# Local attention mask: products in tiles of 32 array rows by 32 columns

### What is the reference?

```python
def local_gqa_attn(x, wq, wk, wv, wo):
    ...
    i = jnp.arange(x.shape[1])
    diff = i[:, None] - i[None, :]
    mask = (diff >= 0) & (diff < WIN)        # WIN = 32
    return merge_heads(sdpa(q, k, v, mask)) @ wo

x = x + global_latent_attn(rmsnorm(x, norm1_w), ...)   # causal
x = x + local_gqa_attn(rmsnorm(x, norm2_w), ...)
...
x = x + _layernorm(_L0_attn_ref(_layernorm(x), ...))
x = x + _layernorm(_L0_ffn_ref(_layernorm(x), ...))
```

### What does the change do?

The table `band` is stored in four slices of 32 keys, repeated in all four groups of 32 partitions. A mask product then uses 32 array rows and 32 columns, with the rows of its own head, in place of all 128 rows. Their number and their columns stay. The planner's duration for a local unit and its first tile shape change with it, and so the order that it builds can change. The score products wait for queries and keys at the first unit of a block alone, for the weights in the first local block alone, and the P times V products wait for the projection at their first unit alone.

```diff
-ROWS, COLS, WHOLE = range(3)
+ROWS, COLS, WHOLE, TILED = range(4)
...
-        return (COLS, ROWS) if k[1] == L else (ROWS, ROWS)
+        return (TILED, ROWS) if k[1] == L else (ROWS, ROWS)
...
-            whole = 0.01 + waves / 2400 + (0 if g else 0.11 + 4 * wide / 2400)
-            part = whole if g else 0.12 + 3 * wide / 2400
+            whole = 0.01 + waves / 2400 + (0 if g else 0.17 + wide / 2400)
+            part = whole
...
-        band = sb("band", [P, 2 * P + 2 * WIN], BF16)
+        band = sb("band", [P, 4, 2 * P + 2 * WIN], BF16)
...
-                pe.wait_ge(qT_in[a], turned(a, b))
-                pe.wait_ge(kT_in[a], 16 * (b + 1))
-                if a == L:
-                    pe.wait_ge(wf_in, 16 * 14)
+                if g == 0 and pr == 0 and half != 1:
+                    pe.wait_ge(qT_in[a], turned(a, b))
+                    pe.wait_ge(kT_in[a], 16 * (b + 1))
+                    if a == L and b == 0:
+                        pe.wait_ge(wf_in, 16 * 14)
...
+                        rows = slice(32 * m, 32 * m + 32)
                         for k in range(4):
-                            pe.matmul(psum[32 * k:32 * k + 32, at[m] + lo:at[m] + hi], identb[:, 32 * k:32 * k + 32],
-                                      band[:, lo:hi], start=True, stop=False, skip_group_check=True)
+                            pe.matmul(psum[32 * k:32 * k + 32, at[m] + lo:at[m] + hi], identb[rows, rows], band[rows, k, lo:hi],
+                                      start=True, stop=False, tile_position=(32 * m, 32 * k), skip_group_check=True)
...
-                pe.matmul(psum[:, 512 * i:512 * i + 2 * P + 2 * WIN], identb[:], band[:], start=True, stop=True, skip_group_check=True)
+                pe.matmul(psum[:, 512 * i:512 * i + 2 * P + 2 * WIN], identb[:], band[:, 0, :], start=True, stop=True, skip_group_check=True)
...
                 if begin:
                     take(pe, s)
+                    wait_freed(pe, ("proj", a, b))
                 o = bank(s)
-                wait_freed(pe, ("proj", a, b))
...
+    band = np.ascontiguousarray(np.tile(band.reshape(4, 32, -1).transpose(1, 0, 2), (4, 1, 1)))
```

### What did one profiled run look like?

How to read it: one execution, slowest core, us unless ns; L and a number is a source line. 1 busy time by engine, 2 the same in 40 slices (tenths; PEclk the granted TensorE clock), 3 DMA queues, 4 the chain that set the end, 5 groups by cost and what they waited for, 6 DMA issues and landing times.

```text
span 490.0 us, 16203 instructions
## 1 busy us (share of the span) xinstructions
PE 434.9 (89%) x6323; PEld 247.6 (51%) x6323; DVE 342.8 (70%) x944; ACT 335.8 (69%) x442; POOL 198.9 (41%) x482
## 2 busy tenths in 40 slices
PE   0417688899999999999998999999999999999998
PEld 0204244444654546457444464466554457667775
DVE  1799998775175764968787269728764757978866
ACT  0125489989789899976989957998889784051010
POOL 4567657787058751620438021512212501612101
PEclk9999599999999999999999999999999999999999
DMA  7531152022103420020003200100000200110000
GB/s 193 146 44 44 43 82 62 1 57 59 22 3 44 45 46 3 3 51 7 3 13 44 46 3 7 44 11 1 8 7 2 46 12 3 33 25 1 11 1 13
DMA packets 47530, 15.81 MB, mean 32 GB/s; under 512 B 40536, under 2 KB 46816, under 8 KB 47456
## 3 DMA queue, kind: packets, MB, share of 16 engines
q1 hardware_dynamic: 44032, 12.10, 13.0%
q10 hardware_dynamic: 3424, 2.68, 1.9%
HBM read 4.15 MB, written 1.05 MB: 11 GB/s over the span
## 4 chain that ended last, share of the span: by engine, by line
PE 52%; DVE 17%; POOL 11%; issue 8%; ACT 8%; DMA 2%; SPq 1%; ACTq 0%; DVEq 0%; POOLq 0%
PE psum L1140 17%; ACT prob L978 8%; PE psum L1111 7%; PE psum L1120 6%; PE psum L1247 5%; PE psum L1236 5%; PE psum L1105 3%; DVE qe_g L1470 2%; PE psum L1206 2%; DVE early L1376 1%; PE psum L1153 1%; DVE early L1372 1%; PE psum L1171 1%; DVE qe_g L1467 1%; PE psum L1224 1%
## 5 line engine op out<-in xcount | busy, mean ns | idle before, releaser
L978 ACT ACTIVATE prob<-psum 128x1024 f32<-128x1024 f32 (+3 forms) x352 | 300.5, 941 | 67.6 <-PE psum L1111 67.0
L1140 PE MATMUL psum<-prob,V 128*32 128x256 f32 (+3 forms) x3040 | 167.6, 350 | 10.0 <-POOL prob L912 5.0
L1140 PEld LDWEIGHTS psum<-prob,V 128*32 128x32 f32 x3040 | 81.6, 110 | 63.1 <-issue 33.9
L1111 PE MATMUL psum<-qT,kT 32*128 32x256 f16 (+3 forms) x1520 | 91.8, 255 | 23.0 <-DMA qT<-qe_g 11.0
L1111 PEld LDWEIGHTS psum<-qT,kT 32*128 32x128 f16 x1520 | 33.2, 92 | 90.0 <-issue 75.3
L912 POOL TENSOR_SCALAR_AFFINE_SELECT prob<-prob 128x512 f32<-128x512 f32 x64 | 43.2, 693 | 38.9 <-ACT prob L978 38.3
L1120 PE MATMUL psum<-band,identb 128*128 128x320 bf16 x279 | 39.8, 299 | 0.0
L930 POOL TENSOR_SCALAR frs<-fmv 128x1 f32<-128x1 f32 x16 | 3.2, 201 | 77.4 <-DVE fmv L1615 77.2
L1120 PEld LDWEIGHTS psum<-band,identb 128*128 128x128 bf16 x279 | 26.9, 98 | 10.3 <-DVE X L1489 0.2
L1247 PE MATMUL psum<-t2T,h1p 128*128 128x512 f16 x128 | 30.3, 380 | 0.0
L1236 PE MATMUL psum<-early,t1T 128*128 128x256 f16 x256 | 30.1, 273 | 0.0
(11 more groups left out here) (213 smaller groups left out, 632.1 us busy)
## 6 DMA issues: line engine op xcount, KB each, us to landing
X<-in_L_attn_hidden_dram SPq DMA_DIRECT2D x8, 128.0 KB, 5.8
early<-in_L_ffn_expert_w_dram ACTq DMA_DIRECT2D x1, 1024.0 KB, 7.0
out_dram<-X SPq DMA_DIRECT2D x16, 64.0 KB, 1.5
rope<-in_rope_dram SPq DMA_DIRECT2D x1, 256.0 KB, 3.6
early<-in_L_ffn_shared_w_dram ACTq DMA_DIRECT2D x2, 128.0 KB, 9.3
qT<-qe_l SPq DMA_TRANSPOSE x16, 2.4
kT<-ke_g SPq DMA_TRANSPOSE x8, 3.0
qT<-qe_g SPq DMA_TRANSPOSE x8, 2.7
```

The source lines that it names most:

```text
L978: act.activation(d, src, ACT.Exp, scale=float(HD) ** -0.5 * QSCALE ** -2).then_inc(exp_done, 1)
L1111: ins = pe.matmul(psum[:, at[m] + c:at[m] + c + w], kT[a][rows, t % kept[a], g, :], query_rows(a, b, g, rows, q, w), start=(a == G and k = ...
L1140: ins = pe.matmul(o[32 * m:32 * m + 32, at + q:at + q + w], V[a][:, t % kept[a], V_AT[g]:V_AT[g] + 32], prob[:, n % NP, m, c:c + w], start ...
```

### How fast was the old version?

| | before |
|---|---|
| median of 3 runs | 493.1 us (492.89 to 494.01) |
| the profiled execution's own time | 491.7 us |
| its span in the profile | 490.0 us |
| TensorE matmul busy | 434.9 us (89%) |
| TensorE weight load busy | 247.6 us (51%) |
| VectorE busy | 342.8 us (70%) |
| ScalarE busy | 335.8 us (69%) |
| GpSimd busy | 198.9 us (41%) |
| mask products (L1105) | 512, 25.5 us busy; 448 of them from 119 to 419 us |
| chain that ended last | PE 52%, DVE 17%, POOL 11%, issue 8%, ACT 8% |

### What happened to the run time?

| | before | after |
|---|---|---|
| median of 4 runs each, same chip | 493.56 us (492.89 to 494.58) | 556.57 us (555.03 to 560.12) |
| the profiled execution's own time | 491.7 us | 555.03 us |
| its span in the profile | 490.0 us | 553.3 us |
| mean granted TensorE clock over the span | 0.990 | 0.938 |
| TensorE matmul busy | 434.9 us | 480.6 us |

The account below looks back on a forecast made before the run. TensorE was taken to set the pace from 119 us. Cheaper mask products save 6 to 13 us of it; with growing waits and an extra shape switch, 5 to 6 us return, giving 487.5 us, range 480 to 496.

Parts of the forecast that it names:

- The direct gain: Mask products of local units: four heads side by side save 6 to 13 us of TensorE over 32 units.
- the extra switch of tile shape: After each P times V product: one more switch of tile shape counts against the saving; no size given.
- I take 5 to 6 us: Whole kernel: of 6 to 13 us saved on TensorE, 5 to 6 us return, as waits for exponentials grow.
- the way to the other side: Planner's order, pulls unchanged: a changed order may lose more than masks give, ending near 497 us; chance of slower 0.24.
- the feed-forward tail: End of the kernel: may starve under a changed order; part of the slower case near 497 us.
- the starving of ScalarE: ScalarE may starve under a changed order; part of the slower case near 497 us, chance of slower 0.24.
- The moved waits: Waits dropped from repeated units: they cost at most some issue time.
- The larger table: First 20 us: 0.24 MB more to load, where the first scores wait for the transposed queries anyway.

Follow-up runs that it names:

- a price of 0.15: Changed kernel with the fixed part of a local unit's duration in the planner at 0.15 in place of 0.17 us: 522.39 us, ratio 1.0577.
- the first shape put back: Changed kernel with the planner's first tile shape of a local unit put back, the new lower duration kept: 512.31 us, ratio 1.0361.

### Why was the prediction wrong?

Forecast were 487.5 us (480 to 496), 5 to 6 us faster. Measured were 556.57 us against 493.56 us, ratio 1.1276: 63 us slower. The main cause is the order in which the planner puts the steps, not anything that the chip does with the new mask products. With the planner's two numbers for a local unit put back and the new mask products kept, the kernel took 489.6 us, 4.2 us faster than the 493.83 us of the kernel before beside it. With the planner's new numbers alone in the kernel before, old mask products and all, it took 557.64 us.

**The direct gain: right in kind and in sum, not in its parts.** The prediction took the mask products of a whole unit from 0.54 to 0.35 us or less, and those of a half unit from 0.39 to 0.18 us. The 0.54 us was read from a chain that starts the group where the products before it end, which is after the group's own start. By the timeline of the old order, from a group's start to that of the next, a whole unit's 16 products of 320 columns went from 0.66 to 0.29 us and a half unit's 8 from 0.39 to 0.26 us. So a whole unit gives 0.37 us and not 0.19, and each half 0.13 us and not 0.21. Against them stands the extra switch of tile shape, which the prediction named and gave no size: behind P times V products a mask group now starts 0.11 us later. Some 20 of the 45 mask groups of the old order stand there, an estimate of 2 us. TensorE's busy time for all 512 mask products fell from 25.5 to 16.0 us. That is 9.5 us, inside the 6 to 13 us forecast, in part by luck, as the errors in the two sizes run against each other. 4.2 us came back as time, against the 5 to 6 us taken.

By the Trainium skill, page "TensorE: Matmul & The Clock Gate", section "Measured speedup vs the span model", tiles that run together take the duration of one matmul and about 4 ns for each further one. With the 304 ns that the trace has for one small mask product at full clock, that is an estimate of 0.36 us for 16 and 0.33 us for 8 products; the trace agrees, with 0.36 and 0.33 us from the first start to the last end. Half the products take nearly the time of all 16, which is why a unit made in halves gains little. The new order makes more of them: 12 groups of 16 mask products and 40 of 8, in place of 19 and 26.

**"I take 5 to 6 us": the step that failed.** It held the order of work fixed and subtracted. The order was not fixed: the price and the first tile shape are inputs of the planner, and the diff changed both. The prediction did name this as the way to the other side, with the feed-forward tail as the place, but sized it at 497 us and at a chance of 0.24 with a bound of 496 us. It had no row for that size. What it had was a list of 112 pulls, given to a tenth, that the diff left as they were; it said so, and took the new order to be nearly as good as the old one. The runs show how far that was off: five sets of inputs for the same work gave 489.6, 512.3, 519.7, 522.4 and 556.6 us, and 0.02 us in one price moved the kernel by 34 us.

**Where the 63 us went.** Span before and after is 490.0 and 553.3 us. Idle products are 26.0 us of the difference, all other matmuls 19.7 us (414.9 against 395.1 us, although the mask products among them fell by 5.8 us), and TensorE idle time 17.6 us (72.7 against 55.1 us).

The larger part, 40.2 us, lies behind the last exponential. In the new order four and a half blocks' second expert products were done by then, before the change six. A block's feed-forward steps wait for each other, so with no attention beside them TensorE has little to do: of the 91.9 us of the tail 55.58 us are idle products. Two pulls that put the feed-forward steps of block 2 ahead of global attention of later blocks gave 519.65 us, and the tail fell from 91.9 to 54.7 us. No run left the idle products out, so whether they themselves hold up work in the tail is open.

The room for these steps is in stretches with attention almost alone, which run at ScalarE's pace, here in the kernel after, from its windows (columns PE, PEld, DVE, ACT, POOL, then the clock):

```profile
262.00:279.00 17.00, 14.18 (x222) 6.59 (x218) 6.44 (x17) 16.34 (x21) 8.55 (x21) 0.95 0.17 33
```

ScalarE is busy for 16.34 of 17 us, so attention loses nothing there, and TensorE waits. With block 2's steps ahead TensorE was busy for 398.1 us up to the last exponential in place of 390.1 us, and that exponential started only 1 us later.

The smaller part, 23.1 us, lies before. It stayed in every new order tried: attention ended at 458.5 to 466.8 us in place of 438.3 us, also where the tail was short. The traces show where it arises. Up to 160 us the new order is ahead, with 103.25 us of exponentials done against 98.59 us. From 160 to 280 us it falls behind, first before, then after:

```profile
160.00:280.00 120.00, 113.85 (x1830) 61.99 (x1822) 82.16 (x217) 105.56 (x135) 48.38 (x114) 1.00 0.15 27
```

```profile
160.00:280.00 120.00, 105.87 (x1578) 56.59 (x1582) 77.00 (x206) 80.75 (x108) 44.07 (x103) 0.85 0.13 26
```

ScalarE, which has all the exponentials to do, is busy for 24.8 us less there, about as much as attention ends late. In the other new orders it is busy for 75.5 to 83.5 us there. So the starving of ScalarE that the prediction named did come. Two things stand in this stretch. The first is a wait in TensorE's fixed order. Its next step at 197 us is a mask product, whose PSUM bank is free only when VectorE has read a feed-forward result out of it:

```profile
202.57 0.47 PE L1107 MATMUL psum<-band,identb 32*32 32x320 bf16 x8 [5.47 <-DVE shd L1611]
```

While it waits, ScalarE gets no scores; from 197 to 202.5 us it does nothing. With block 2's feed-forward steps put first, with a price of 0.15, and with the old masks in the new order, the same wait is 5.5 to 6.0 us long. With the first shape put back it is gone, and there attention ended earliest of the new orders, at 458.5 us.

The second is the clock. From 197 to 215 us, with the wait in it, the granted clock is 0.50, its lower level, 1.2 in place of 2.4 GHz. In other stretches it is at that level for part of the time. The chain of waits after, in a stretch of 7 us with a mean clock of 0.55:

```profile
246.37 1.50 PE psum L1142 x16
247.86 0.48 PE psum L1107 x15
...
249.51 1.86 PE psum L1142 x16
```

The same 16 P times V products take 1.00 us at full clock. TensorE is busy for all of these 7 us, so there the lower clock sets the pace. Over the whole span the mean clock stands for 34 us of full-speed time not granted (0.062 of 553.3 us), against 5 us before (0.010 of 490.0 us). By the Trainium skill, page "TensorE: Matmul & The Clock Gate", section "Terms", the penalty is the throttled time multiplied by the share of pulses withheld, which is this same estimate; the trace agrees in size, with 25.5 us more of busy time for the same matmuls (19.7 us and the 5.8 us saved on masks). How much of the 23.1 us is the clock and how much the order of waits was not separated by a run. The clock alone does not set it: with the old masks in the new order the clock from 160 to 280 us was 0.90 in place of 0.85, and ScalarE was busy for as little, 80.38 us.

**The waits, the table and the shape switch.** The moved waits were said to be worth little; with the tiles alone in the old order the kernel took 490.38 us, with the moved waits as well 489.6 us, within each other's intervals. The larger table was put at nothing, because the first scores wait for the transposed queries anyway, but that wait itself ends later: the first exponential starts at 34.0 and 34.1 us in the two kernels with the small table and at 34.8 to 35.2 us in the six with the large one. In the same traces a block of the input takes 5.4 and 5.8 us from its issue to its landing with the small table and 6.2 to 7.1 us with the large one. So about 1 us of the direct gain may be lost at the start; no run changed the table alone. The extra switch of shape costs 0.11 us each time, as said above.

### What carries over to other kernels?

Where a program plans its own order from prices, a price is not a description but part of the code: change the instructions first with the plan held fixed, measure that (here 4.2 us), and then let the plan move. Priorities that give a good plan with one set of prices need not do so with another, and the first thing to ask of such a diff is whether the planner's inputs are in it. Here the planner's own estimate of the end said it: 483.0 us for the old order, 541.1 us for the new, and 499.2, 503.2 and 505.3 us for the three others that took 512.3, 519.7 and 522.4 us.

In a kernel of two kinds of work, one at the pace of ScalarE and one a chain of dependent steps, time is lost at both ends when they are not mixed: the count of the chain's steps done when the other work ends (here 96 against 72 of 128 products) reads this straight off the trace.

### What had not been expected of the hardware

In the new order the small tiles brought less than the spread of the runs. With the large mask products it took 557.64 us (two runs, 555.45 and 559.83) and with the small ones 556.57 us (four runs, 555.03 to 560.12), though the mask's busy time fell from 29.6 to 19.7 us. The clock went the other way: 0.954 and 0.963 in the two runs with the large products, 0.930 to 0.948 in the four with the small ones. In the old order it was 0.979 to 0.986 in the runs of the kernel before that stand beside it and 0.976 to 0.993 with the small tiles, which shows no clear difference. So the 9.9 us that the small products save on TensorE stand beside a lower granted clock in this order and not in the other. With two runs on one side this is a hint and not a finding, and no run here isolates why.
